# Causal attention stage: mask in VectorE's maxima and on the exponentials, instead of in matmuls

**Profile.** One profiled execution on the slowest core, in us unless ns is written; L12 is line 12 of the kernel. 1 busy time (PEld: TensorE's weight loads), 2 busy tenths in 40 slices (PEclk: granted clock), 3 DMA queues, 4 the chain that ended last, 5 costly groups with the idle time before them and its releaser, 6 DMA issues. The chain is left out here.

```text
span 2125.7 us, 33833 instructions
## 1 busy us (share of the span) xinstructions
PE 1822.4 (86%) x11428; PEld 1151.1 (54%) x11428; DVE 1281.0 (60%) x2726; ACT 843.8 (40%) x1713; POOL 743.6 (35%) x960
## 2 busy tenths in 40 slices
PE   3899999998499999996777855999999998399997
PEld 1333333332178888885666742555555554277775
DVE  2777777776255655544777763656566554256665
ACT  1476766666422222222333321545554444212221
POOL 2232222231024343332122142435554322225556
PEclk8799999998589999998889985999999998689998
DMA  6634434540200000001101136334433240300000
GB/s 141 133 99 98 93 98 102 122 102 2 81 1 1 0 0 0 0 1 47 36 29 49 35 100 109 74 82 103 102 73 82 63 93 3 112 18 19 15 20 23
DMA packets 91368, 125.44 MB, mean 59 GB/s; under 512 B 13720, under 2 KB 45920, under 8 KB 91232
## 3 DMA queue, kind: packets, MB, share of 16 engines
q1 hardware_dynamic: 85088, 121.55, 23.9%
q0 software_dynamic: 6144, 2.12, 0.5%
HBM read 80.53 MB, written 42.99 MB: 58 GB/s over the span
## 5 line engine op out<-in xcount | busy, mean ns | idle before, releaser
L546 DVE TENSOR_REDUCE A_nm<-A_s 128x2 f32<-128x1024 f32 x256 | 310.0, 1224 | 141.2 <-PE A_s L357 141.0
L688 ACT ACTIVATE A_PT<-A_ring 128x512 f32<-128x512 f32 x512 | 278.0, 595 | 165.0 <-PE A_ring L374 162.1
L546 DVE TENSOR_REDUCE D_nm<-D_s 128x2 f32<-128x256 f32 (+3 forms) x256 | 208.3, 822 | 206.9 <-PE D_s L362 206.4
L688 ACT ACTIVATE D_PT<-D_ring 128x512 f32<-128x512 f32 (+1 forms) x384 | 181.2, 524 | 242.5 <-PE D_ring L382 240.9
L1264 DVE SCALAR_TENSOR_TENSOR all_X<-B_bank_d,B_gates,all_X 128x256 f32 (+1 forms) x160 | 77.1, 482 | 137.2 <-PE B_bank_d L82 135.3
L1408 POOL TENSOR_TENSOR B_acc_b<-B_acc_b,B_scaled 128x256 f32<-128x256 f32 x160 | 119.3, 746 | 114.7 <-ACT B_scaled L1352 107.4
L357 PEld LDWEIGHTS A_s<-A_KS,A_QS 48*128 48x128 f32 x512 | 50.5, 193 | 193.6 <-issue 145.0
L357 PE MATMUL A_s<-A_KS,A_QS 48*128 48x512 f32 x512 | 132.8, 515 | 24.0 <-DMA A_KS<-A_scratch_k 19.6
L398 PE MATMUL A_av<-A_PT,A_V 128*17 128x512 f32 x1024 | 145.8, 644 | 0.0
L374 PE MATMUL A_ring<-A_QS,A_KS 50*128 50x512 f32 x512 | 116.5, 446 | 25.8 <-ACT A_PT L688 18.4
L82 PE MATMUL B_bank_d<-B_w_hi,B_x_hi 128*128 128x512 f32 x320 | 128.4, 401 | 0.0
(11 more groups left out here) (313 smaller groups left out, 4259.5 us busy)
## 6 DMA issues: line engine op xcount, KB each, us to landing
A_QS<-A_scratch_q SPq DMA_DIRECT2D x32, 256.0 KB, 3.9
A_KS<-A_scratch_k SPq DMA_DIRECT2D x32, 256.0 KB, 6.8
D_QS<-D_scratch_q SPq DMA_DIRECT2D x32, 256.0 KB, 3.8
D_KS<-D_scratch_k SPq DMA_DIRECT2D x32, 256.0 KB, 7.2
all_X<-in_x_dram SPq DMA_DIRECT2D x8, 512.0 KB, 7.9
A_c_t<-in_ctxT_dram SPq DMA_DIRECT2D x8, 512.0 KB, 8.9
A_scratch_q<-A_q_hi SPq DMA_DIRECT2D x16, 256.0 KB
A_scratch_q<-A_q_lo SPq DMA_DIRECT2D x16, 256.0 KB
```

The costliest lines, as they stand in the source:

```text
L546: dve.tensor_reduce(nm[:, G % 2, :].rearrange("p (e u) -> p e u", e=2)[:, :, u], s_ps[:, i % 2, :, 0:n], axis=AX.X, op=ALU.max, negate=Tru ...
L688: act.activation(PT[:, 2 * u + e, 0:n], ring[:, bank_of[key], 0:n], ACT.Exp, scale=DH ** -0.5).then_inc(act_took, 1)
```

**Timings so far.**

- median of 3 runs: 2127.81 us (2124.35 to 2136.0)
- profiled execution: 2127.58 us, its span 2125.7 us
- PE (TensorE matmul) busy: 1822.4 us (86%)
- DVE (VectorE) busy: 1281.0 us (60%)
- ACT (ScalarE) busy: 843.8 us (40%)
- POOL (GpSimd) busy: 743.6 us (35%)

**Computes.**

```python
x1, x2 = xh[..., 0::2], xh[..., 1::2]                      # rotary embedding of q_in and k_in
q = (q_in @ Wq.T + bq).reshape(B, S, H, D)                 # B=8, S=512, H=16, D=16
k = (k_in @ Wk.T + bk).reshape(B, S, H, D)
v = (v_in @ Wv.T + bv).reshape(B, S, H, D)
scores = jnp.einsum('bqhd,bkhd->bhqk', q, k) / sqrt(D)
causal = jnp.tril(jnp.ones((S, S), dtype=bool))
scores = jnp.where(causal[None, None], scores, -jnp.inf)
attn = jax.nn.softmax(scores, axis=-1)
ctx = jnp.einsum('bhqk,bkhd->bqhd', attn, v).reshape(B, S, E)
x1 = _layer_norm(x + ctx @ out_proj_w.T + out_proj_b, ln1_w, ln1_b)
```

**Change tried.** The bfloat16 matmuls with the identity are gone in both orientations, and so are their tables. The maxima are taken by two instructions per step, one for each head: each adds a table (zero, and a very large negative number for later keys in the last 128 columns) to the scores, writes the sum back to PSUM, and takes the smallest of the negated sums. The exponentials of the diagonal block are computed unmasked, and VectorE puts zeros over the later keys with a predicated copy, two heads (2 x 128 columns) in each, one step after the exponentials. The values product waits for that copy.

```diff
@@ scores
-                                     KS[rows(e, KS_ROWS), b % 2, NPAIR * g + pr, 0:n], start=True, stop=not layer1)
-                if layer1:
-                    for c in range(2):
-                        for e in range(2):
-                            made = pe.matmul(s_ps[:, i % 2, e, t * P + HALF * c:n], identh[rows(e, HALF), c, :], mask_q[rows(e, HALF), c, HALF * c:P],
-                                             start=False, stop=c == 1)
+                                     KS[rows(e, KS_ROWS), b % 2, NPAIR * g + pr, 0:n], start=True, stop=True)
@@ scores_t
-                        if not layer1:
+                        if kc == part[-1][0]:
                             made.then_inc(ring_ready, 1)
-                    if layer1:
-                        for c in range(2):
-                            for e in range(2):
-                                made = pe.matmul(out[e][:, at:at + HALF * (c + 1)], identh[rows(e, HALF), c, :], mask_k[rows(e, HALF), c, 0:HALF * (c + 1)],
-                                                 start=False, stop=c == 1, skip_group_check=True)
-                                if c == 1 and kc == part[-1][0]:
-                                    made.then_inc(ring_ready, 1)
@@ values
-                taken(pe, ("st", G, last_unit[kc], 1))
+                if layer1:
+                    pe.wait_ge(shaded, 2 * TB * G + shades[last_unit[kc]])
+                else:
+                    taken(pe, ("st", G, last_unit[kc], 1))
@@ maxima
                 dve.wait_ge(s_ready, i + 1)
+                if layer1:
+                    for e in range(2):
+                        at = STEPS * e + u
+                        made = dve.tensor_tensor_reduce(s_ps[:, i % 2, e, 0:n], s_ps[:, i % 2, e, 0:n], mask_s[:, S - n:S], -1.0, BIG, ALU.add, ALU.min,
+                                                        nm[:, G % 2, at:at + 1])
+                    made.then_inc(max_done, 1)
+                    return
...
+            def shade(G, u):
+
+                taken(dve, ("st", G, u, 1))
+                for kc, at, n in unit(u)[0]:
+                    dve.copy_predicated(PT[:, 2 * u:2 * u + 2, at:at + P], future[:], nothing[:]).then_inc(shaded, 1)
@@ the VectorE loop
+                    if layer1 and step - 1 in unit_at:
+                        shade(G, unit_at[step - 1])
```

More of the change, by code:

```diff
@@ L130, in mha_phase @@
             yve, yrstd = k.sb("yve", [P, TB]), k.sb("yrstd", [P, TB])
-            identh, mask_q, mask_k = (k.sb(n, [P, 2, P], BF16) for n in ("identh", "mask_q", "mask_k"))
+            nothing, future = k.sb("nothing", [P, 2, P]), k.sb("future", [P, 2, P], U8)
+            mask_s = k.sb("mask_s", [P, S])
         else:
@@ L154, in mha_phase @@
             roped, even_parts, odd_parts = [sem(f"roped{i}") for i in range(2)], sem("even_parts"), sem("odd_parts")
-            bo_ready, bo_added, mask_made, mask_in = sem("bo_ready"), sem("bo_added"), sem("mask_made"), sem("mask_in")
+            bo_ready, bo_added, mask_made, shaded = sem("bo_ready"), sem("bo_added"), sem("mask_made"), sem("shaded")
             tables_in = sem("tables_in")
@@ L187, in mha_phase @@
         last_read = [max(i for i, kc in enumerate(av_order) if place[kc][0] == j) for j in range(len(pieces))]
+        shades = list(itertools.accumulate(len(part) for part in pieces for _ in range(NPAIR)))
         def unit(u):
@@ L317, in _ @@
                 load_ctx(1)
[L318 to L321, removed]
             store_half(0, 0)
@@ L374, in scores_t @@
                         made = pe.matmul(out[e][:, at:at + n], KS[rows(e, KT_ROWS), b % 2, NPAIR * g + pr, kc * P:(kc + 1) * P],
-                                         QS[rows(e, KT_ROWS), b % 2, NPAIR * g + pr, S - n:S], start=kc == part[0][0], stop=not layer1,
+                                         QS[rows(e, KT_ROWS), b % 2, NPAIR * g + pr, S - n:S], start=kc == part[0][0], stop=True,
                                          skip_group_check=True)
-                        if not layer1:
+                        if kc == part[-1][0]:
                             made.then_inc(ring_ready, 1)
-                    if layer1:
-                        for c in range(2):
-                            for e in range(2):
-                                made = pe.matmul(out[e][:, at:at + HALF * (c + 1)], identh[rows(e, HALF), c, :], mask_k[rows(e, HALF), c, 0:HALF * (c + 1)],
-                                                 start=False, stop=c == 1, skip_group_check=True)
-                                if c == 1 and kc == part[-1][0]:
-                                    made.then_inc(ring_ready, 1)
             def values(G, i):
@@ L482, in _ @@
             pe.wait_ge(consts, 1)
-            if layer1:
-                pe.wait_ge(mask_in, 48)
             for u in range(STEPS):
@@ L622, in _ @@
                 dve.tensor_tensor(bo2[:], ring[:, bank_of[("bo", 0)], 0:D], bo[:], ALU.add).then_inc(dve_took, 1)
+                dve.wait_ge(mask_made, 7)
             for G in range(2):
@@ L802, in set_masks @@
             def set_masks():
[L803 to L807, removed]
+                pool.memset(mask_s[:], 0.0).then_inc(mask_made, 1)
+                pool.memset(nothing[:], 1.0).then_inc(mask_made, 1)
+                pool.wait_ge(mask_made, 2)
+                pool.affine_select(out=mask_s[:, S - P:S], in_=mask_s[:, S - P:S], compare_op=ALU.is_ge, fill=-BIG, base=0,
+                                   pattern=[[-1, P]], channel_multiplier=1).then_inc(mask_made, 1)
+                for e in range(2):
+                    pool.affine_select(out=nothing[:, e, :], in_=nothing[:, e, :], compare_op=ALU.is_ge, fill=0.0, base=-1,
                                        pattern=[[-1, P]], channel_multiplier=1).then_inc(mask_made, 1)
[L809 to L812, removed]
+                pool.wait_ge(mask_made, 5)
+                pool.tensor_copy(future[:], nothing[:]).then_inc(mask_made, 1)
+                pool.wait_ge(mask_made, 6)
+                pool.memset(nothing[:], 0.0).then_inc(mask_made, 1)
             pool.memset(mhalf[:], -0.5).then_inc(half_set, 1)
```

**After the run.** New time over old: 1.0449, so slower.

The kernel after takes 2228.24 us (median; 2225.81 to 2231.23), 1.0449 times the time of before, 95% interval 1.0403 to 1.0494. Beside it the kernel before took 2130.0 us (median of four). That is about 98 us slower where 44 us were forecast, still inside the range's upper end of 2240 us, but more than twice the forecast difference. The profiled execution has a span of 2228.3 us.

A forecast was written before the change was run, and what follows sets the result against it. Stage D, bound by TensorE, was to become bound by VectorE: 1.2 us more per group over 32 groups, about +40 us, plus a few us in the 16 opening steps, giving 2172 us (2115 to 2240).

The forecast's parts named there:

- The mask matmuls gone: Stage D, TensorE: removing 2,048 small matmuls frees 50 to 130 us, 1.6 to 4 us per group.
- Masked maxima: Stage D, VectorE: two two-tensor operations replace one reduction, about 270 ns more in each of 256 steps, 70 us.
- Predicated copies: Stage D, VectorE: 256 copies of 256 elements at about 500 ns each, adding 130 us.
- this risk: Stage D, VectorE: predicated copies working in SBUF beside a busy GpSimd could take longer still; no size given.
- The bound moves to VectorE: Stage D: VectorE has 494 us of work, about 15.4 us per group; with gaps, 16.5 to 17.5 us.

**Why the prediction had the direction right and the size wrong.**

The main cause: VectorE's 256 predicated copies, above all the time in which they stand behind GpSimd's tensor operations. With the zeros added to a kernel that had no masks at all, its attention stage went from 497 to 586 us, and the program from 0.987 to 1.040 of the time of before. With both VectorE parts in place and each copy replaced by a statistics instruction of about the same length with a single SBUF input, the stage fell from 621 to 548 us, and the program from 1.045 to 1.017. The change sums up as follows, with each part first by the stage lengths of single executions, then by the ratios of the whole program (each of these is uncertain by up to 20 us).

| part | stage, us | ratios, us |
|---|---|---|
| the mask matmuls gone | -27 | -27 |
| the masked maxima | +14 | +27 |
| 256 further instructions of 0.42 us and their waits | +37 | +35 |
| what makes the copies longer than that | +73 | +60 |

**The mask matmuls gone: the forecast took them to hold 50 to 130 us of TensorE's path.** Too large. Without any mask work the program took 0.987 of its time before, and the stage lost 27 us, not 50. Sets of four small matmuls held TensorE for an estimated 0.10 us or more each, but part of that time was already a wait for VectorE, and that wait came back: for the split maxima TensorE waited 8.9 us before and 23.0 us without mask work.

**Masked maxima: forecast as 70 us more of VectorE.** Too large too. They do run as two instructions for each head, a main one and a read of the accumulator (512 reads of 141 ns), but the read overlaps the next main instruction: VectorE's busy time rose by 37 us, and with the maxima alone the program took 1.000 of its time before (0.996 to 1.004). The Trainium skill, "VectorE: DVE Perf Modes", section "Two Vector instructions with no wait between them", says that an operation which writes out its accumulator is two instructions; the trace agrees, with 512 DVE_READ_ACCUMULATOR2_ANT beside 512 main instructions.

**Predicated copies: forecast as 256 of 500 ns, 130 us.** Wrong for the single copy, and near in the total by luck. Undisturbed, a copy takes 442 ns, less than forecast. On average it takes 662 ns: the 110 copies beside a GpSimd instruction take 955 ns on average and up to 2845 ns, and (662 - 442) ns x 256 = 56 us of standing still. With zeros alone VectorE's busy time rose by 134 us, less than 256 x 662 ns, as the records of neighbouring instructions overlap; so the forecast's 130 us came out. The forecast named this risk in a sentence and gave it no price, though the trace before held a hint in the same stage, a small cast in SBUF with a median of 176 ns and a longest of 1936 ns:

```profile
L553 DVE CAST D_nm<-D_nm x32: 174/176/1936, 1305.4 to 1787.8; 128x16 fp32r<-128x16 f32 x32
```

The statistic that took the copies' place, with one SBUF input, never took more than 428 ns, 125 of them beside a GpSimd instruction. The Trainium skill, "SBUF — State Buffer", section "🔬 SBUF: two separate sides", says that a VectorE operation with two SBUF inputs and a GpSimd operation that reads SBUF need the same port pair, which whichever starts first holds for its whole instruction. The trace fits that: the copy reads a mask and the zeros from SBUF, all 59 copies above 460 ns lie beside a tensor operation or a cast of GpSimd, the six that start at different points inside GpSimd's 2.36 us product with the norm's weights all end 0.30 us behind its end, and with its destination moved to another tile the copy was stretched all the same (up to 2615 ns). That the second input is the reason isn't shown by these runs alone: the statistic also writes much less, and the small cast above was stretched with one SBUF input.

**The bound moves to VectorE, nearly full, with 1 to 2 us of gaps per group.** This is the step that failed. VectorE's total was near the forecast: 469 us measured, 494 forecast. But the stage took 622 us, so VectorE idled 153 us, (622 - 469) / 32 = 4.8 us per group, where the forecast had 32 to 64 us in all. Stretched copies aren't the only reason: with the statistic in their place VectorE still idled (548 - 411) / 32 = 4.3 us per group. The gap is mostly a wait for scores (143 us, against 206 us before). TensorE waits for outputs, split maxima and zeros that can stand behind a long copy in VectorE's list, then VectorE waits for scores that TensorE could not start. So the stage never became VectorE's alone: the 56 us by which the copies were stretched came out nearly whole or more, as 60 to 73 us, and not as work hidden in idle time. With the statistic in place of the copies the program lost 35 us, near the 44 forecast; the stretching that the forecast left without a price makes the rest.

**Rivals.** That the zeros hurt because the values product waits for them: with the copies sent to a spare tile and that wait gone, the program still took 1.041 of its time before (1.036 to 1.047, against 1.045, 1.040 to 1.049); at most some 10 us, not clear of noise. That TensorE, rid of 2,048 matmuls, is granted a lower clock and so loses: without mask work the clock was 0.89 of full speed (0.92 before), and with the matmuls put back beside the new work it was 0.81 against 0.77, and the time 1.061 of before. The clock fell together with TensorE's waits. What stays open is how much the fall adds once VectorE is late: with the statistic in place of the copies TensorE was busy 457 us at a clock of 0.84, with the copies 498 us at 0.77, for the same 2,700 matmuls.

**What to carry to other kernels.**

When work moves to VectorE, price each instruction by what GpSimd does at the same time, not only by its length alone: a copy with two SBUF inputs took 442 ns undisturbed and 955 ns on average beside a GpSimd instruction. A busy share of 75% doesn't mean slack where two engines run in-order lists that wait for each other: VectorE idled over 4 us per group with and without the stretched copies, and 56 us of stretching still cost about that much time. And work taken off the busiest engine can return less than its busy time if that engine was already waiting in turns: 27 us here, of an estimated 50 or more.

**What the hardware showed that was not expected.**

Masking inside the maxima was cheap for VectorE: the masked pair for two heads at 128 columns costs two main instructions of about 310 ns and two reads of 141 ns that overlap what follows them, and in all 37 us of VectorE over 256 steps. The program lost 27 us by it, uncertain by nearly 20 us. Two neighbouring copies, 0.9 us of work, once lasted 2.87 us. GpSimd can be held up too: its 128x1024 product with the norm's weights took at most 2366 ns in the kernel before, and once 3142 ns in the kernel after, where it started while a copy was running.
